# The first fourteen ring loads of 512 KB as seven loads of 1 MB

### What does this kernel compute?

```python
# cross attention: keys and values are the context, its last 128 rows
# replaced by projections of the tokens; one head of width 1024
Q = h @ Wq.T + bq;  K_new = h @ Wk.T + bk;  V_new = h @ Wv.T + bv
K = ctx with its last 128 rows = K_new;  V = ctx with its last 128 rows = V_new
x = x + softmax(Q @ K.T / sqrt(1024) + mask) @ V
# self attention: linear ("lightning") attention of 16 heads with decay,
# rotary positions, RMS norm of the result, output projection Wo
x = x + rms_norm(lightning(rotary(h @ Wq2), rotary(h @ Wk2), h @ Wv2)) @ Wo
# feed-forward with ternary weights: w_q = clip(round(w / mean|w|), -1, 1)
hidden = silu(bit_linear(h, w_gate)) * bit_linear(h, w_up)
x = x + bit_linear(rms_norm(hidden), w_down)
```

### What was edited?

The first fourteen ring loads (and unit 9, which came sixteenth) become seven loads of two units with consecutive numbers and one single load of unit 10. Each pair takes two neighbouring slots, which are now views of one tensor, and signals one semaphore, that of its first slot; for this the weights and the context lie in memory with two units side by side in a row of 8 KB. The order of the first loads becomes (12, 13), (0, 1), (2, 3), (14, 15), (4, 5), (6, 7), (8, 9), 10; the mask, which is loaded behind unit 15, now comes ahead of units 4 to 10. The remaining loads are of single units, in the order as before, in rows of 4 KB out of the 8 KB ones; the feed-forward loads keep their places but for the first, which was ahead of units 23 and 9 and is now behind unit 9 and ahead of 23. The pairs get slots as follows: the first six are free, and the pair (8, 9) takes the slots of (0, 1), so it waits until unit 1 was used. In the kernel before, the first wait was that of unit 15 for unit 0.

```diff
-LOADS = [5, 12, 2, 13, 0, 1, 3, 14, 10, 4, 8, 6, 7, 15, 23, 9, 16, 11, 20, 21, ...
+LOADS = [(12, 13), (0, 1), (2, 3), (14, 15), (4, 5), (6, 7), (8, 9), (10,), (23,), (16,), (11,), (20,), (21,), ...
...
 def ring_slots():
-    holds, turns = [None] * (R + RX), [0] * (R + RX)
-    slot, turn, last = {}, {}, {}
-    for k in LOADS:
-        own = [*range(R), *range(R, R + RX)] if k in UQ else range(R if k < ULK else RL)
-        s = min(own, key=lambda n: -1 if holds[n] is None else holds[n])
-        slot[k], last[k] = s, holds[s]
-        holds[s] = k
+    holds, turns = [None] * (RX + R), [0] * (RX + R)
+    slot, first, turn, last = {}, {}, {}, {}
+    for load in LOADS:
+        n = len(load)
+        low = 0 if load[0] in UQ else RX
+        high = RX + (R if load[0] < ULK else RL)
+        held = lambda s: max(-1 if holds[m] is None else holds[m] for m in range(s, s + n))
+        s = min([*range(RX, high - n + 1), *range(low, RX)], key=held)
         turns[s] += 1
-        turn[k] = turns[s]
-    return slot, turn, last
+        last[load] = held(s)
+        for m, k in enumerate(load):
+            slot[k], first[k], turn[k] = s + m, s, turns[s]
+            holds[s + m] = k
+    return slot, first, turn, last
...
-GATE_BEFORE = [14, 16, 19, 19, 20, 24, 24, 26, 26, 27, 28, 28, 28, 28, 28, 28]
+GATE_BEFORE = [8, 9, 12, 12, 13, 17, 17, 19, 19, 20, 21, 21, 21, 21, 21, 21]
...
-        ring = [at(f"ring{s}", 128 + 4 * s if s < R else 112 + 4 * (s - R), [P, 1024], F32) for s in range(R + RX)]
+        rings = at("ring", 112, [P, 1024 * (RX + R)], F32)
+        ring = [rings[:, 1024 * s:1024 * s + 1024] for s in range(RX + R)]
...
         def wait_unit(eng, k):
-            eng.wait_ge(ring_landed[SLOT[k]], 16 * TURN[k])
+            eng.wait_ge(ring_landed[FIRST[k]], 16 * TURN[k])
...
-                    if LAST[n] is not None:
+                    if LAST[n] >= 0:
...
                         sp.wait_ge(unit_used, LAST[n] + 1)
-                    sp.dma_start(ring[SLOT[n]][:], source(n)).then_inc(ring_landed[SLOT[n]], 16)
+                    s = FIRST[n[0]]
+                    sp.dma_start(rings[:, 1024 * s:1024 * (s + len(n))], source(n)).then_inc(ring_landed[s], 16)
...
+    def paired(units):
+        return units.reshape(-1, 2, P, E).transpose(0, 2, 1, 3).reshape(-1, P, 2 * E)
```

More of the change, by code:

```diff
@@ L43 @@
 UNITS = ULK + 32
-LOADS = [5, 12, 2, 13, 0, 1, 3, 14, 10, 4, 8, 6, 7, 15, 23, 9, 16, 11, 20, 21, 22, 28, 17, 30, 31, 18, 19, 29, 24, 26, 34, 25, 37, 27, 39, 36, 40, 32, 38, 35, 42, 33, 43, 44, 49, 41, 45, 46, 47, 50, 48, 52, 51, 53, 54, 55, 57, 56, 61, 58, 65, 68, 60, 59, 70, 62, 69, 63, 64, 67, 66]
+LOADS = [(12, 13), (0, 1), (2, 3), (14, 15), (4, 5), (6, 7), (8, 9), (10,), (23,), (16,), (11,), (20,), (21,), (22,), (28,), (17,), (30,), (31,), (18,), (19,), (29,), (24,), (26,), (34,), (25,), (37,), (27,), (39,), (36,), (40,), (32,), (38,), (35,), (42,), (33,), (43,), (44,), (49,), (41,), (45,), (46,), (47,), (50,), (48,), (52,), (51,), (53,), (54,), (55,), (57,), (56,), (61,), (58,), (65,), (68,), (60,), (59,), (70,), (62,), (69,), (63,), (64,), (67,), (66,)]
 R, RL, RX = 11, 8, 4
 def slots_of(room):
-    return [(room - 128) // 4, (room - 128) // 4 + 1]
+    return [(room - 112) // 4, (room - 112) // 4 + 1]
 def ring_slots():
-    holds, turns = [None] * (R + RX), [0] * (R + RX)
-    slot, turn, last = {}, {}, {}
-    for k in LOADS:
-        own = [*range(R), *range(R, R + RX)] if k in UQ else range(R if k < ULK else RL)
-        s = min(own, key=lambda n: -1 if holds[n] is None else holds[n])
-        slot[k], last[k] = s, holds[s]
-        holds[s] = k
-        turns[s] += 1
-        turn[k] = turns[s]
-    return slot, turn, last
-SLOT, TURN, LAST = ring_slots()
+    holds, turns = [None] * (RX + R), [0] * (RX + R)
[6 more added lines that the diff above has]
+        s = min([*range(RX, high - n + 1), *range(low, RX)], key=held)
+        turns[s] += 1
+        last[load] = held(s)
[3 more added lines that the diff above has]
+    return slot, first, turn, last
+SLOT, FIRST, TURN, LAST = ring_slots()
+ARRIVAL = [k for load in LOADS for k in load]
 def units_before(room):
-    return max(k for k in LOADS if SLOT[k] in slots_of(room)) + 1
+    return max(k for k in ARRIVAL if SLOT[k] in slots_of(room)) + 1
 NG = 16
@@ L83 @@
 DOWN_ROOMS = [UP_ROOMS[n] for n in FREED] + [128, 136, 144, 152]
-GATE_BEFORE = [14, 16, 19, 19, 20, 24, 24, 26, 26, 27, 28, 28, 28, 28, 28, 28]
-UP_BEFORE = [39, 40, 42, 42, 42, 42, 43, 43, 43, 43, 43, 43, 46, 46, 46, 47]
-DOWN_BEFORE = [67, 69, 71, 71, 71, 71, 71, 71, 71, 71, 71, 71, 71, 71, 71, 71]
+GATE_BEFORE = [8, 9, 12, 12, 13, 17, 17, 19, 19, 20, 21, 21, 21, 21, 21, 21]
+UP_BEFORE = [32, 33, 35, 35, 35, 35, 36, 36, 36, 36, 36, 36, 39, 39, 39, 40]
+DOWN_BEFORE = [60, 62, 64, 64, 64, 64, 64, 64, 64, 64, 64, 64, 64, 64, 64, 64]
 ACT_SUMS = {'scores0': 2, 'keys00': 3, 'keys03': 8, 'exp1': 9, 'keys11': 11, 'keys13': 13, 'scores2': 14, 'keys21': 15, 'keys23': 16, 'scores3': 19, 'exp3': 28, 'own': 32, 'output': 34, 'residual': 37, 'tokens': 38, 'gated0': 39, 'gated1': 40, 'squared1': 41, 'gated2': 42, 'gated3': 43, 'hidden': 44}
@@ L106, in dma_order @@
     order = []
-    for n in range(UNITS + 1):
+    for n in range(len(LOADS) + 1):
         order += [("f", f) for b, f in places if b == n]
-        order += [("a", k) for k in LOADS[n:n + 1]]
+        order += [("a", load) for load in LOADS[n:n + 1]]
     return order
 ORDER = dma_order()
-MASK_AFTER = LOADS.index(UC[3])
+MASK_AFTER = next(n for n, load in enumerate(LOADS) if UC[3] in load)
 WO_CHUNKS = [0, 1, 4, 5, 2, 3, 6, 7]
@@ L265, in build @@
         lnw_landed = sem("lnw_landed")
-        ring_landed = [sem(f"ring_landed{s}") for s in range(R + RX)]
+        ring_landed = [sem(f"ring_landed{s}") for s in range(RX + R)]
         ffn_landed = [sem(f"ffn_landed{s}") for s in range(NG)]
@@ L374, in _, with source @@
             sp.dma_start(x[:], x_in).then_inc(x_landed, 16)
[L376 to L380, removed]
+            def source(load):
+                k = load[0]
+                if k >= ULK:
+                    units, n = wl, k - ULK
+                elif k in UC:
+                    units, n = ctx, UC.index(k)
+                else:
+                    units, n = wx, next(EB * first + own.index(k) for first, own in enumerate((UQ, UK, UV)) if k in own)
+                return units[n // 2][:, 1024 * (n % 2):1024 * (n % 2 + len(load))]
             for kind, n in ORDER:
                 if kind == "a":
-                    if LAST[n] is not None:
+                    if LAST[n] >= 0:
                         sp.wait_ge(unit_used, LAST[n] + 1)
-                    sp.dma_start(ring[SLOT[n]][:], source(n)).then_inc(ring_landed[SLOT[n]], 16)
+                    s = FIRST[n[0]]
+                    sp.dma_start(rings[:, 1024 * s:1024 * (s + len(n))], source(n)).then_inc(ring_landed[s], 16)
                 else:
@@ L1296 @@
     shared = {
-        "wx": np.concatenate([rows(a[f"L0_xattn_W{n}"].T) for n in "qkv"]),
+        "wx": paired(np.concatenate([rows(a[f"L0_xattn_W{n}"].T) for n in "qkv"])),
         "bv": a["L0_xattn_bv"],
-        "wl": np.concatenate([*(rows(a[f"L0_attn_W{n}"]) for n in "kqv"), rows(a["L0_attn_Wo"])[WO_CHUNKS]]),
+        "wl": paired(np.concatenate([*(rows(a[f"L0_attn_W{n}"]) for n in "kqv"), rows(a["L0_attn_Wo"])[WO_CHUNKS]])),
         "wf": np.concatenate([hidden_units(a["L0_ffn_w_gate"]), hidden_units(a["L0_ffn_w_up"]), down]),
@@ L1314 @@
             "mask": np.concatenate([mask[:, :KO], mask[:, KO:][:, order]], axis=1).reshape(P, 2, 1024).transpose(1, 0, 2),
-            "ctx": old.reshape(VT, P, E),
+            "ctx": paired(np.concatenate([old, np.zeros((P, E), old.dtype)]).reshape(VT + 1, P, E)),
             "tables_in": np.concatenate([rot, *columns, dist], axis=1),
```

### What does the profiler show before the change?

One profiled execution on the slowest core, in us unless ns is written; L12 is line 12 of the kernel. 1 busy time (PEld: TensorE's weight loads), 2 busy tenths in 40 slices (PEclk: granted clock), 3 DMA queues, 4 the chain that ended last, 5 costly groups with the idle time before them and its releaser, 6 DMA issues.

```text
span 302.0 us, 2358 instructions; the slowest of 8 cores (297.1 to 302.0 us)
## 1 busy us (share of the span) xinstructions
PE 234.3 (78%) x844; PEld 111.3 (37%) x844; DVE 171.3 (57%) x189; ACT 148.1 (49%) x162; POOL 9.3 (3%) x17
## 2 busy tenths in 40 slices
PE   0599999999889948979848876588997789720274
PEld 0454534554355314534323432233652234320121
DVE  2220202121222188699984896879635485858994
ACT  1100361348348506590067402362968178875991
POOL 0100000000000000000000100000003310000000
PEclk9998878898899879998879879999899969975559
DMA  6999995999999998999999999999999999995001
GB/s 187 309 327 350 337 344 193 372 243 326 332 356 343 341 339 329 282 331 333 348 339 329 338 352 340 339 334 313 323 314 303 334 333 350 343 347 201 0 0 35
DMA packets 18045, 89.75 MB, mean 297 GB/s; under 512 B 2025, under 2 KB 2153, under 8 KB 12018
## 3 DMA queue, kind: packets, MB, share of 16 engines
q1 hardware_dynamic: 17648, 88.74, 87.5%
q10 hardware_dynamic: 386, 0.87, 1.0%
HBM read 89.34 MB, written 0.26 MB: 297 GB/s over the span
## 4 chain that ended last, share of the span: by engine, by line
DMA 26%; PE 13%; DVE 8%; SPq 2%; issue 1%; DVEq 0%
DMA ring<-wl 19%; DMA ffn_raw<-wf 8%; PE ps L946 5%; DVE w_pair L668 3%; DVE tern_pair L673 3%; PE ps L1251 3%; PE ps L1188 2%; PE ps L955 1%; PE ps L1145 1%; SPq L409 1%; PE ps L966 0%; SPq L387 0%; PE ps L962 0%; DVE xd L851 0%; DVE xd L923 0%
## 5 line engine op out<-in xcount | busy, mean ns | idle before, releaser
L946 PE MATMUL ps<-ring,xT 128*128 128x512 f32 x152 | 81.9, 693 | 16.1 <-DMA ring<-wl 8.8
L464 ACT ACTIVATE junk<-ffn_pair 128x2048 fp8e4<-128x2048 f32 x32 | 61.1, 1910 | 30.0 <-DMA ffn_pair<-wf 29.2
L946 PEld LDWEIGHTS ps<-ring,xT 128*128 128x128 f32 x152 | 32.1, 219 | 59.5 <-issue 42.6
L484 ACT ACTIVATE w_pair<-ffn_pair,scalars 128x4096 int16<-128x4096 f32 x13 | 47.6, 3703 | 11.6 <-DVE scalars L653 11.6
L673 DVE TENSOR_SCALAR tern_pair<-w_pair 128x4096 fp8e4<-128x4096 int16 (+1 forms) x23 | 44.8, 1966 | 1.4
L630 DVE TENSOR_REDUCE scalars<-ffn_pair 128x1 f32<-128x2048 f32 x14 | 31.4, 2280 | 11.9 <-DMA ffn_pair<-wf 11.9
L991 PE MATMUL ps<-keysT,qT 128*128 128x512 f32 x64 | 32.7, 670 | 0.1
L501 ACT COPY keysT<-ps 128x512 f32<-128x512 f32 x15 | 8.7, 582 | 39.7 <-PE ps L966 39.7
L716 DVE COPY keysT<-ps 128x512 f32<-128x512 f32 x15 | 10.4, 690 | 30.5 <-PE ps L966 30.5
L966 PE MATMUL ps<-ident,ring 128*128 128x128 f32 x120 | 18.2, 302 | 11.7 <-DMA ring<-ctx 11.3
L1009 PE MATMUL ps<-ring,pT 128*128 128x512 f32 x48 | 23.5, 614 | 0.5 <-DVE pT L754 0.4
(11 more groups left out here) (161 smaller groups left out, 189.0 us busy)
## 6 DMA issues: line engine op xcount, KB each, us to landing
ffn_pair<-wf SPq DMA_DIRECT2D x46, 1024.0 KB, 16.8
ring<-wl SPq DMA_DIRECT2D x32, 512.0 KB, 10.7
ring<-wx SPq DMA_DIRECT2D x24, 512.0 KB, 15.5
ring<-ctx SPq DMA_DIRECT2D x15, 512.0 KB, 9.8
ffn_raw<-wf SPq DMA_DIRECT2D x1, 1024.0 KB, 22.0
ffn_raw<-wf SPq DMA_DIRECT2D x2, 512.0 KB, 22.9
x<-x_in SPq DMA_DIRECT2D x1, 512.0 KB, 5.5
sc<-mask SPq DMA_DIRECT2D x1, 512.0 KB, 11.0
```

The source lines that it names most:

```text
L464: nc.scalar.activation(junk[:], raw[f], ACT.Abs, accum_out=absacc[:, f:f + 1], saturate=False).then_inc(abs_act, 1)
L484: nc.scalar.activation(w16_of(r), raw_of(r), ACT.Copy, scale=wscale[:, m:m + 1]).then_inc(round_act, 1)
L946: ins = nc.tensor.matmul(ps[:, b + h, :], lhs[:, c, :], ring[SLOT[units[c]]][:, 512 * h:512 * h + 512], start=(c == 0), stop=(stop and c = ...
```

### What were the times without the change?

| what | before |
|---|---|
| time, median of 3 runs | 306.52 us |
| span of the profiled execution, slowest of 8 cores | 302.0 us |
| busy share: TensorE, VectorE, ScalarE | 78%, 57%, 49% |
| DMA packets, bytes | 18045, 89.75 MB |
| mean rate of the core's 16 DMA engines | 297 GB/s |
| packets under 8 KB | 12018 |

### What was expected?

Up to about 60 us TensorE was taken to set the pace, behind that nearly always busy DMA engines; 306.5 us less 2.3 us (2.5 us earlier start, 0.2 us off for the mask) gave 304.2 us, between 301.5 and 307.0 us.

### What happened to the run time?

Slower: a run takes 9.3% more time than it did.

The changed kernel takes 336.44 us (median of four runs, 335.60 to 337.33) against 306.70 us for the kernel before in the same comparison: a ratio of 1.093, with a 95% interval of 1.088 to 1.098. It is 29.7 us slower, far outside the range that was forecast. The medians here are of all executions, the ratios and their intervals only of those in which the cores of neither die ran longer than the others at a lower granted clock, so the two differ a little (336.44 / 306.70 is 1.097).

A forecast was written before the change was run, and what follows sets the result against it.

The forecast's parts named there:

- the seven large loads: Early transfers: rows of 8 KB may raise 309 and 327 GB/s to 350, mostly just lengthening the wait for slots.
- the earlier start of TensorE: At the start: units 12 and 13 both there at about 9.5 us, projection at about 14.2 us; about 2.5 us off.
- the mask ahead of units 4 and 5: Early loads: the mask leaves units 4 and 5 little slack; 0.2 us taken off the gain.
- the gain of 2.3 us: Whole kernel: TensorE's start about 2.5 us earlier, less 0.2 us for the mask, taken off 306.5 us.
- the gain is carried to the end: Behind the gap at 48 us: DMA engines nearly always busy, so the 2.3 us reach the end.
- a gap in the transfers at 48 us: Slice 45.3 to 52.9 us, DMA five tenths busy: slots come free earlier, so the gap ends about 2.3 us earlier.
- The rival named beside the forecast: Paired slots hold loads back, units 4 to 7 stall the query projection, clock falls earlier: 307.5 us; no separate chance given.

### Why was the prediction wrong?

**The main cause was not in the sum at all.** The prediction priced the seven large loads and the earlier start of TensorE, and looked no further than 60 us. To make fourteen units loadable in pairs, the change lays out all units two by two in rows of 8 KB, and the 57 units that are still loaded singly then read 4 KB, leave out 4 KB, and so on. This cost was put at nothing. Such loads came at a median of 256 GB/s, down to 154, where the contiguous ones came at 333 GB/s; a packet took 0.33 us of an engine instead of 0.17 us in the clearest stretch. With only the layout of those 57 units put back, and all of the new schedule kept, the kernel took 308.2 us instead of 336.4 us. With only the layout put into the kernel before, for all 71 units, it took 340.2 us. The layout therefore accounts for the loss; the 1.8 us between 308.2 us and the 306.4 us of the kernel before are within the noise (ratio 0.999 to 1.011). The size fits as well: 57 units of 0.524 MB are 29.9 MB, which is 90 us at 333 GB/s and 117 us at 256 GB/s. These 27 us are an estimate from medians; 28 us were measured.

**TensorE's earlier start came true, and lasted 10 us.** Two context units in the first transfer were to bring the first projection from 16.70 us to about 14.2 us; over the eight cores it came from a median of 16.29 us to 13.88 us. But the mask ahead of units 4 and 5 was priced at 0.2 us, and the second projection, which uses those units, then waited 1.6 to 3.2 us for them on every core. It began at a median of 24.67 us, against 24.77 us before. So the gain of 2.3 us was gone at 25 us, and the term that was mis-sized is this wait. The 0.52 MB of the mask are 1.5 us at the 342 GB/s of that slice, an estimate; the two units now also land as one transfer behind unit 15. No run put the mask alone back.

**That the gain is carried to the end was wrong, even without the layout.** With the new schedule and contiguous single units the second projection began at a median of 24.54 us, no more than 0.2 us ahead of the kernel before. The step by which a gain was to reach the end does not hold either. The prediction took a gap in the transfers at 48 us, where 193 GB/s moved in a fortieth of the profile, from the page of core 0 for that of the program. The same row of core 1, in the same execution of the kernel before, has none there, only a smaller dip just behind it (242 GB/s):

```profile
GB/s 197 327 320 353 337 336 361 242 349 330 334 333 365 339 338 244 322 326 326 344 346 325 347 350 339 349 304 336 319 283 332 327 343 340 351 338 140 0 0 35
```

Core 0 moves 193 GB/s in that slice (45 to 53 us), the other seven 272 to 376 GB/s. Where the engines are busy anyway, a slot that comes free earlier has little to give; this is argued from the rows, no run tested it. In the run with the new schedule and contiguous single units the time can be followed to the projection in the third block of keys (L968 is the projection line there, L946 before). Here is core 4 of that run:

```profile
107.35 3.75 PE L968 MATMUL ps<-ring,xT 128*128 128x512 f32 x4 [3.99 <-DMA ring<-wx]
...
112.81 8.94 PE L968 MATMUL ps<-ring,xT 128*128 128x512 f32 x12 [1.49 <-DMA ring<-wx]
```

and core 4 of the kernel before:

```profile
107.52 2.75 PE L946 MATMUL ps<-ring,xT 128*128 128x512 f32 x4 [3.42 <-DMA ring<-wx]
...
111.90 7.13 PE L946 MATMUL ps<-ring,xT 128*128 128x512 f32 x12 [0.86 <-DMA ring<-wx]
```

Over the eight cores this projection begins at a median of 107.5 us before and 108.0 us with the new schedule, and it waits for its load in both. Behind that point the loads wait for slots in both kernels, and longer in the new schedule: the slice at about 115 to 123 us moves 90 to 231 GB/s on the eight cores, the one at 113 to 121 us before 214 to 329 GB/s. The granted clock was lower there as well: 0.50 to 0.76 of full speed from 112 to 120 us over the eight cores, against 0.71 to 1.00 before, and on core 4 the same twelve matmuls took 8.94 us instead of 7.13 us. What brings that lower clock was not tested.

**The rival named beside the forecast had one step right and missed the main cause.** It had the paired slots hold loads back, the units behind the mask stall the query projection and the clock fall earlier, and ended at 307.5 us. The stall came, and took the start's gain. The new schedule alone takes 308.2 us, in no measurable distance from the kernel before, so that number is about right for the schedule and says nothing of the 30 us.

The Trainium skill would have raised the question. "DMA: Bandwidth & Descriptors", section "Latency and other measured facts", has copies of tiles of 128 rows of 16 KiB slow down at row pitches that are large powers of two (207 GB/s at 512 KiB, 103 GB/s at 4 MiB), restored by 4 KiB more of pitch, and calls the cause, rows that fall on the same memory channels, an inference. The runs here agree in kind, but at far smaller distances: 8 and 16 KB are slow, and 12 KB, which is 8 KB and 4 KB more, is fast. The 24 KB pitch is no power of two and yet cost 9 us, so powers of two are not the whole of it here. The Trainium skill's "Perfetto Trace Analysis", section "DMA Optimizations", advises batching small transfers into larger ones, as from 2 KB to 4 KB or 8 KB. Here, from 4 KB to 8 KB, there was little to gain: 4 KB rows that lie together came at 333 GB/s and the 8 KB rows at 342 GB/s.

### What carries over to other kernels?

When a change alters how data lie in memory, list every load that reads them, not only those that the change is about, and price each one's row and pitch (the distance in memory from one row to the next). Reading half of a doubled row is not free: 4 KB out of every 8 KB about halved the rate of such loads at worst (154 against a median of 333 GB/s), so units that are loaded singly belong in a piece of their own, or at a pitch like 12 KB that has been measured. Where the engines stay at nine tenths busy while the rate falls, look at the time of a packet and not for a wait. A gap that one core's page shows must be looked for on the other cores before it is taken for the kernel's, and a time before is compared with a time after on the same core or over all cores: core 0 was the latest of the eight at the first scores before (38.90 us, median 37.2), and set beside core 1 after (35.53 us, median of all 36.8) it would have shown a gain of 3 us that was not there. And an earlier start is worth only as much as the next load that TensorE needs allows.

### What did the runs show of the hardware?

- The rate of 4 KB reads depends on their pitch, and not in one direction: 333 to 336 GB/s without gaps, 256 to 261 at 8 KB, 331 at 12 KB, 280 at 16 KB, 315 at 24 KB (medians of busy stretches over the eight cores, which all read).
- At a pitch of 8 KB the rate of one pattern varies a lot in the same run. From 40 to 44 us all eight cores of the changed kernel moved 168 to 193 GB/s, and from 216 to 220 us 159 to 392 GB/s, side by side. Two rules were tried: that 4 KB pieces must not all be an even number of pieces apart, and that only powers of two cost. Neither fits 24 KB. What decides the rate, also between cores that read at the same time, stays open.
- Doubling the rows from 4 KB to 8 KB at contiguous reads went with 3% more rate (333 against 342 GB/s in the kernel before).
